# Interleaved value products in one context attention, and other transfer steps in three expert mixtures, of a four-layer decoder

## The edit

In the gated form of the context attention (layer four alone), TensorE issues two of a batch's four units at each tile instead of four at every second tile. VectorE multiplies two units at each tile, and sums the exponentials of tile n in step n, after these multiplies, instead of those of tile n-1 before them. In the mixtures, expert fetches 2 and 3 wait until gathers 0 and 1 have landed; the outputs come back in four transfers instead of two; and the additions to x are ordered so that those of one quarter with the same k follow each other with no wait between them.

```diff
-                    def out(b):
+                    def out(b, half=0):
...
-                            for u in range(PAIRS // 2):
+                            for u in range(half * PAIRS // 4, (half + 1) * PAIRS // 4):
...
-                        if n % 2 == 0 and n >= 4:
-                            out((n - 4) // 2)
+                        if n >= 4 and (gated is not None or n % 2 == 0):
+                            out((n - 4) // 2, n % 2)
...
-                            if 1 <= n <= NT:
-                                weigh(n - 1)
-                            if n % 2 == 0 and n >= 4:
+                            if n >= 4:
                                 b = (n - 4) // 2
-                                for u in range(PAIRS // 2):
+                                for u in range(n % 2 * PAIRS // 4, (n % 2 + 1) * PAIRS // 4):
...
+                            if n < NT:
+                                weigh(n)
...
-            s_back = [ph.sem("outputs_loaded") for _ in range(2)]
+            BACK = 4
+            s_back = [ph.sem("outputs_loaded") for _ in range(BACK)]
...
                             sp.wait_ge(s_up, n - AHEAD + 1)
+                        elif n >= 2:
+                            sp.wait_ge(s_sorted[n - 2], 16)
...
-                    for h in range(2):
-                        ts = slice(h * NT // 2, (h + 1) * NT // 2)
+                    for h in range(BACK):
+                        ts = slice(h * NT // BACK, (h + 1) * NT // BACK)
...
-                    for t in range(NT):
-                        if t % (NT // 2) == 0:
-                            dve.wait_ge(s_back[t // (NT // 2)], 16)
+                    for h in range(BACK):
+                        dve.wait_ge(s_back[h], 16)
                         for k in range(top):
-                            link(dve, s_chain, c, dve.scalar_tensor_tensor(self.x[:, t, :], yg[:, t, k, :], gate[:, k, t:t + 1],
-                                                                           self.x[:, t, :], ALU.mult, ALU.add))
+                            if k:
+                                dve.wait_ge(s_chain, c[0])
+                            for t in range(h * NT // BACK, (h + 1) * NT // BACK):
+                                dve.scalar_tensor_tensor(self.x[:, t, :], yg[:, t, k, :], gate[:, k, t:t + 1],
+                                                         self.x[:, t, :], ALU.mult, ALU.add).then_inc(s_chain, 1)
+                                c[0] += 1
```

## The program it belongs to

```python
# fourth layer, context attention: 16 heads of 64
qh = jnp.einsum('bld,hdk->hblk', q, w_qs)
kh = jnp.einsum('bld,hdk->hblk', k, w_ks)
vh = jnp.einsum('bld,hdk->hblk', v, w_vs)
attn = jax.nn.softmax(jnp.einsum('hblk,hbmk->hblm', qh, kh), axis=-1)
out = jnp.einsum('hblm,hbmk->hblk', attn, vh) * qh
...
return out @ w_proj.T + b_proj

# fourth layer, mixture of 8 experts, two per row
topk_w, topk_idx = jax.lax.top_k(softmax(xf @ router_w.T + router_b), 2)
topk_w = topk_w / jnp.sum(topk_w, axis=-1, keepdims=True)
...
for e in range(8):
    h = jax.nn.gelu(xf @ w1[e].T + b1[e], approximate=False)
    out = out + w_dense[:, e:e + 1] * (h @ w2[e].T + b2[e])
```

## Where the time went without the edit

| what | value |
|---|---|
| median of 3 runs | 1686.13 us (1684.56 to 1688.74) |
| the profiled execution, its own time | 1684.7 us |
| its span in the profile | 1682.6 us |
| mean granted TensorE clock, share of full speed | 0.888 |
| busy: TensorE, VectorE, ScalarE, GpSimd | 1301.2, 1079.0, 739.0, 319.5 us |
| expert loads of 578 KB, 38 of them, median issue to landing | 6.3 us |
| row gathers, 61 of them, issue to landing, least / median / most | 2.4 / 5.2 / 9.5 us |

### Profiler output for the unedited kernel

How to read it: one execution, slowest core, us unless ns; L and a number is a source line. 1 busy time by engine, 2 the same in 40 slices (tenths; PEclk the granted TensorE clock), 3 DMA queues, 4 the chain that set the end, 5 groups by cost and what they waited for, 6 DMA issues and landing times. The chain is left out here.

```text
span 1682.6 us, 26700 instructions
## 1 busy us (share of the span) xinstructions
PE 1301.2 (77%) x9821; PEld 876.8 (52%) x9821; DVE 1079.0 (64%) x2174; ACT 739.0 (44%) x1617; POOL 319.5 (19%) x299
## 2 busy tenths in 40 slices
PE   5755688479898889888988876959987567876775
PEld 3432445346555655655556545926644454445664
DVE  3777576577757876787677754258777337857332
ACT  2243145257546753766376611317655236123132
POOL 1111106240003001200210014420020430013054
PEclk7887786699999999999999987979998787988888
DMA  3000000100000001000100016810000540100175
GB/s 125 10 15 1 14 1 1 40 20 2 1 20 20 1 1 38 1 2 1 38 1 2 1 39 224 281 38 1 1 12 3 147 154 1 46 7 0 28 239 195
DMA packets 30033, 74.65 MB, mean 44 GB/s; under 512 B 4657, under 2 KB 16049, under 8 KB 29521
## 3 DMA queue, kind: packets, MB, share of 16 engines
q1 hardware_dynamic: 26000, 64.95, 11.2%
q0 software_dynamic: 3904, 8.00, 2.0%
HBM read 65.80 MB, written 7.14 MB: 43 GB/s over the span
## 5 line engine op out<-in xcount | busy, mean ns | idle before, releaser
L2106 ACT ACTIVATE region<-ps,nmax 128x256 f32<-128x256 f32 (+1 forms) x512 | 173.1, 429 | 42.6 <-DVE nmax L2315 41.3
L2315 DVE TENSOR_REDUCE nmax<-ps 128x4 f32<-128x512 f32 (+1 forms) x128 | 122.2, 955 | 59.0 <-PE ps L1778 57.3
L2156 POOL TENSOR_TENSOR rstd<-var,constants 128x4 f32<-128x4 f32 x24 | 24.2, 1008 | 542.0 <-DVE var L2223 542.0
L1790 PE MATMUL ps<-constants,region 128*128 128x128 f32 x768 | 112.0, 280 | 0.0
L2271 DVE COPY turned_probs<-ps 128x512 f32<-128x512 f32 x160 | 106.3, 681 | 6.0 <-PE ps L1790 6.0
L453 POOL TENSOR_TENSOR rstd<-var,constants 128x4 f32<-128x4 f32 x30 | 31.9, 1063 | 387.8 <-DVE var L433 316.8
L2502 PE MATMUL ps<-sortedT,expert 128*128 128x128 f32 x672 | 90.9, 286 | 12.0 <-issue 8.1
L1790 PEld LDWEIGHTS ps<-constants,region 128*128 128x128 f32 x768 | 89.6, 144 | 8.6 <-DVE turned_probs L2271 6.0
L2502 PEld LDWEIGHTS ps<-sortedT,expert 128*128 128x128 f32 x672 | 83.9, 200 | 15.4 <-issue 9.2
L676 PE MATMUL ps<-Kx,Qs 64*128 64x256 f32 (+1 forms) x320 | 72.7, 451 | 17.6 <-ACT region L2106 8.1
L460 PE MATMUL ps<-identb 128*128 128x512 bf16 x77 | 28.7, 535 | 68.1 <-PEq L2425 24.4
(11 more groups left out here) (411 smaller groups left out, 3127.3 us busy)
## 6 DMA issues: line engine op xcount, KB each, us to landing
expert<-in_L_experts SPq DMA_DIRECT2D x38, 578.0 KB, 6.3
expert<-in_L_experts SPq DMA_DIRECT2D x23, 768.0 KB, 5.8
w_attn<-in_inner_attn SPq DMA_DIRECT2D x10, 385.5 KB, 3.6
normal_rows<-nrm SPq DMA_DIRECT2D x5, 512.0 KB, 3.7
selections<-in_selections SPq DMA_DIRECT2D x1, 2112.0 KB, 11.6
w_L_xattn<-in_L_xattn SPq DMA_DIRECT2D x2, 1056.0 KB, 6.0
gathered<-output_rows SPq DMA_DIRECT2D x4, 512.0 KB, 4.3
w_ffn<-in_inner_ffn SPq DMA_DIRECT2D x4, 384.5 KB, 4.0
```

What stands on the lines that cost most here:

```text
L1790: last = pe.transpose(self.bank(4 + m % 2)[:, j * P:(j + 1) * P], pr[:, n % 3, kb, j, :], c["ident"])
L2106: act.activation(pr[:, n % 3, 0:q + 1, j, :], heads4(n)[:, j, :, :], ACT.Exp, bias=nmax[:, n % 4, j:j + 1]).then_inc(s_exp, 1)
L2315: dve.tensor_reduce(nmax[:, n % 4, :], heads4(n).rearrange("p j k c -> p j (k c)"), AX.X, ALU.max, negate=True).then_inc(s_max, 1)
```

## Measured

New time over old: 0.992, so faster.

The changed kernel took 1673.85 us (median of 4 runs, 1673.08 to 1674.28) against 1685.35 us for the kernel before beside it. The ratio of after to before is 0.992, with a 95% interval of 0.9903 to 0.9936. The medians are 11.5 us apart. The profiled execution took 1674.28 us, with a span of 1672.2 us.

The account below looks back on a forecast made before the run. The prediction took layer four's context attention to be bound by a loop through all engines. Attention 8 us, mixtures' load back and additions 3.5 and held fetches 1.5 sum to 13 us, giving 1673 us, range 1668 to 1679.

Parts of the forecast that it names:

- VectorE alone sets the pace, some 5.3 us per tile; the attention gives 8 us.: Layer four's context attention: with two units per tile VectorE alone paces, about 5.3 us per tile; 8 us gained.
- Loading back in quarters and the closer additions give 3.5 us.: Ends of the three mixtures: load back in quarters saves about 1.1 or 0.6 us, additions some 0.4; 3.5 us together.
- the term of the additions: Mixtures' additions to x: following each other every 0.385 us and lasting 0.35, they give back some 0.4 of 6.16 us.
- Holding back experts 2 and 3 frees the gathers: 1.5 us gained.: Start of each mixture: delaying these fetches frees the gathers, 0.5 us each, 1.5 us in all.
- The way to the other side: Late experts stall third slots 3 us or more, TensorE paces attention, leaving 2 us; about 1687 us; same 0.04, slower 0.01.

## Looking back

### Why the prediction was right in its time, and where its terms were wrong

The forecast was 1673 us; the kernel took 1673.85. The main cause of the gain is the context attention of layer four, which went from 59.4 to 50.9 us: TensorE no longer puts four value units, and behind them the next scores, after a turning that waits for GpSimd. With the split of the value products alone the stage took 51.7 us, with the later sum alone 56.2, with both 50.9, and the kernel with only these edits took 8.6 us less than before by the medians (ratio 0.9944, 0.9916 to 0.9972).

- **"VectorE alone sets the pace, some 5.3 us per tile; the attention gives 8 us."** Right in kind, and close in size. VectorE ran with no idle time through the steady tiles. The forecast counted 10.6 us of work for two tiles; the rows that it names give 10.4 (two times 3.82 and four times 0.69). The step was 4.97 us, less than half of either, because two multiplies whose products are both ready take 1.21 us from the first one's start to the next instruction (1533.94 to 1535.15). The first four tiles did lose 1.1 us each to the exponential. The maximum of tile 7 came 34.8 us after the first one instead of 41.1, 6.3 us and not 4.6 us sooner. The drain, from that maximum to the last multiply, fell from 18.3 to 16.0 us and not to the 14.7 forecast; in it TensorE ran for a while at the lower of its two clock levels (granted clock 0.63 in the three microseconds from 1551, where 0.5 is 1.2 GHz and 1.0 is 2.4 GHz). The two misses nearly cancel: 8.5 us. With the same attention code, but without the held fetches, another kernel's last 24 value products ran at full clock. There the drain took 14.6 us, as forecast, and the stage gave 10.0 us. The clock also rose in the steady tiles, from 0.62 to 1.00 around a turning, which the forecast did not count; its share of the gain was not measured apart.

- **"Loading back in quarters and the closer additions give 3.5 us."** The mechanism was right, and the term of the additions was mis-sized. The tails, from a mixture's last scatter to its last addition, gave 6.4 us. The earlier first landing gave 3.0 of them (1.16, 0.70 and 1.14 us, forecast 1.1, 0.6 and 1.1). The additions gave 3.4, where the forecast's 3.5 leaves 0.7 for them (its 0.4 us for sixteen would make 1.0 over the three mixtures): the idle time between instructions was taken for all that the waits cost. Sixteen additions took 4.79 us and not 6.16. With a wait in between, each started 0.385 us after the one before it. Eleven of the new fifteen steps don't wait for the addition before them, and they come out at 0.26 us each, although an addition lasts 0.35 us. Instructions with no wait between them overlap, and waits take away that overlap besides the gap that the rows show. The Trainium skill, VectorE: DVE Perf Modes, section "The DRAIN you can't avoid", says both that leaving out semaphores between chained copies saves nothing and that a next operation that is not held starts earlier. In this case the trace agrees with the second and not with the first: 0.26 us against 0.385 per addition.

- **"Holding back experts 2 and 3 frees the gathers: 1.5 us gained."** This step failed. The hold lets the fetches of the third and fourth slot's expert weights wait until the rows of the first two slots have landed. Put alone into the kernel before, it gave a ratio of 1.0006 (0.9987 to 1.0025). That interval still holds a gain of 1.5 us, so the stages have to decide. The first gather did land sooner: in layer two the first expert product started 3.5 us after the gather's issue, not 6.1. But the later gathers were not freed. The held fetches and those of the next experts went out on top of gathers 2 and 3 (DMA share 0.12 in the first four microseconds of the last mixture's gathers, then 0.89 and 0.94), and the median landing of a gather rose from 5.2 to 6.4 us. Slots count from 0, and the transposed rows of slots 2 and 3 are copied out together, so the third slot (slot 2) needs both gathers. In the last mixture the transposition of slot 3 waited 2.74 us for its gather. TensorE was granted 0.57 of full speed in the six microseconds that followed, where it had 1.00 in that place before. The third slot's product started 11.4 us after the first gather's issue instead of 9.0. The body, from the first gather to the last scatter, took 59.6 and 61.2 us with the hold and 56.9 to 58.4 us in five traces without. In layer two the third slot did start 1.5 us sooner, but the fourth was level again (15.8 us against 15.7), and the body took 74.8 and 77.0 us, against 74.6 to 75.8. In layer three it took 43.3 and 44.8 us, against 44.5 to 45.4, so a small gain there is open. With a longer hold, until gather 3 had landed, the last mixture's transposition of slot 3 came at 6.5 us and not at 10.4, and the third slot waited 7 us for its expert instead. The Trainium skill, DMA: Bandwidth & Descriptors, section "Issuing engines are not separate DMA queues", states that transfers of any issuing engine run on the same DMA engines and interleave. The two holds agree with that: gather 3, issued by GpSimd, was late with the sync queue's fetches in flight and in time without them.

- **The way to the other side** was a third slot that stalls for its late expert and a TensorE that paces the attention. The third slot did start 2.4 us later in the last mixture, but for its gather and not for its expert, and in the other two it started sooner. The attention was not paced by TensorE.

That the sum came out right is in part luck. The additions gave some 2.7 us more than forecast, and the hold did not give its 1.5. The attention and the tails together gave 14.9 us between the two profiled executions, more than the 11.5 us between the medians. Between those two executions the bodies cost 5.7 us, and 1.7 us was gained ahead of any change. With the hold taken out again the bodies were as before the change, but the kernel's ratio to before (0.9927, 0.9902 to 0.9952) cannot be told from 0.992. So how much of the 5.7 us belongs to a typical run stays open.

### What to carry to other kernels

In an in-order engine's program, a block of work that has to wait should not stand ahead of work that another engine is about to need: splitting the block evenly over the steps did most of it here (7.7 us alone, where both edits gave 8.5). Before a fetch is held back to let another transfer through, look at what its delay will collide with; the transfers are not fewer, and idle DMA time ahead of the burst is lost. When waits are removed between independent instructions of one engine, count start-to-start times, not the gaps.

### What was not expected of the hardware

- VectorE overlaps consecutive instructions that have no wait between them: additions of 0.35 us each start some 0.26 us apart, and two multiplies that last 0.69 us each when alone take 1.28 us together from the start of the first to the end of the second.
- The gathers of 128 rows landed 2.4 us after their issue at best, and up to 9.5 us with expert fetches in flight. The transposition of slot 3 in the last mixture came 6.5 us after the first gather's issue with the next fetches held back until that slot's rows had landed, and 10.4 us with them in flight.
- TensorE's granted clock was low after a pause of 2.7 us in the last mixture: the product that followed took 2.08 us where the same one took 1.16 us without the pause.
- The same attention code took 50.9 us in two traces and 49.4 in a third. The stage's last 24 products took 7.28 us where a stretch at the lower clock fell on them (granted clock 0.72 over their first six microseconds) and 5.84 us where none did.
